# Splitting the set-up of a four-layer graph kernel into a part for the index columns and a part for the biases

## The chip, the cores and the metric

The kernel runs on one core of a Trainium2 chip. The metric is the device time of one execution, in microseconds. Engines are named as the profile names them: PE (TensorE), DVE (VectorE), ACT (ScalarE), POOL (GpSimd), SP (SyncE, which here only issues transfers); SPq is a transfer issued by SP's queue. L1112 is line 1112 of the kernel before.

## The reference

`x` is 50,000 x 128, float32; there are 12,500 edges (`src`, `dst`, sorted by `dst`) with a relation each. Four graph layers run one after the other, each on `h = relu(layernorm(x))` and each added to `x`. What matters here is the first, a Chebyshev convolution done twice with biases `b1` and `b2`:

```python
w = (src != dst); deg = segment_sum(w, src, N)
dis = where(deg > 0, rsqrt(maximum(deg, 1)), 0)
norm = dis[src] * dis[dst] * w
def cheb(x, W0, W1, b):
    Tx1 = -segment_sum(norm[:, None] * x[src], dst, N)
    return x @ W0 + Tx1 @ W1 + b
h = relu(cheb(x, W1_0, W1_1, b1)); h = relu(cheb(h, W2_0, W2_1, b2))
```

The second layer is a GRU with messages, the third a FiLM layer over four relations with `h_bias`, the fourth a projection of neighbours and of the node itself with `b_neigh + b_self`.

## The kernel before

The work is in three phases (`first_phase`, `second_phase`, `third_phase`), each closed by a barrier of all engines. Every phase is a set of stages. A stage gives, for each engine, steps with a lag, and `weave` writes them out in the order of one list, `plan`; so every engine's instructions stand in a fixed order, and an engine that waits holds up all that stands behind it on its queue. Nodes are worked in 98 blocks of 512 rows (stage `n`), edges in 25 blocks of four tiles of 128 (`c.tiles` is 100).

The first phase's plan begins with `setup`, `deg`, `table`, `look`; node blocks are strewn in between them (14 over the 27 positions of `deg`, then about 1.3 for each position of `look`).

- `setup` (`Setup`, L936 to L1078). SP issues 28 loads and small stores (L955): four index columns of 128 x 100 words (`src_columns`, `dst_columns`, `dst_before`, `dst_long_before`) first, then further index tiles, four weights, five bias rows spread over 128 partitions, gate biases, and zeros. Apart from its last wait (L975), this is SP's own pace. POOL fills constants and then waits for `ready` (L1003). DVE waits until all loads of that one semaphore have landed (L1016), works up the index columns (L1019 to L1036; `src_row` is the list of rows to gather), and then splits four bias rows each into three bf16 parts (L1039 to L1060, eight instructions a bias, each waiting for the one before it). The last DVE instruction, `spread` (L1062), a flag on whether the destinations are sorted, raises `ready`. PE, ACT and POOL all wait for `ready` before anything else.
- `deg` (`Degrees`). POOL gathers the source rows of the edges, four indirect transfers a block into a ring of seven blocks (L1112); SP, two positions later, writes each block to `s_x0` (L1121, `keep`). DVE makes one-hot tiles of the source and destination numbers (L1133, L1139) and PE sums them into degrees (L1149).
- `table` (`Table`). DVE, PE and SP turn the degrees into a table of degree and slot for each node; its last DVE instruction is L1186, its store is L1231 on SP, behind the last `keep`. POOL waits for the store.
- `look` (`Look`). POOL looks up degree and slot of both ends of every edge, 200 indirect transfers (L1286); the first edge stage (`s0a`) runs beside it.

A flag read from `spread` (`spread_on`) guards paths for unsorted destinations; with these inputs they aren't taken. Two lines carry the order around the change:

```python
dve.wait_ge(self.loaded, 16 * self.loads)      # L1016, all loads
pool.wait_ge(self.ready, 1)                    # L1003, all of DVE's set-up
```

Of the kernel before, what the change touches and what calls it, by code (L numbers as in the profile page):

```python
# [110 lines left out]
def tiles(ap, width=P):  # L111
    return ap.rearrange("p (t d) -> p t d", d=width)
# [823 lines left out]
class Setup(Stage):  # L936


    def __init__(self, w, c, args, scratch, bank):
        self.w, self.c, self.args, self.nc, self.count, self.bank = w, c, args, w.nc, 1, bank  # L940
        self.loaded, self.zeroed, self.filled, self.split, self.flagged, self.summed, self.ready, self.pooled = (
            w.sem(f"set_{n}") for n in ("loaded", "zeroed", "filled", "split", "flagged", "summed", "ready", "pooled"))
        self.loads = 0
        self.zero = scratch(P)
        self.part_i = scratch(4 * c.tiles, I32)
        self.high, self.rest = scratch(P), scratch(P)
        self.thirds = [w.sb(f"set_third{k}", [P, P], BF16) for k in range(3)]
        self.flag, self.some, self.away = scratch(2 * c.tiles), scratch(1), scratch(c.tiles)

    def sync(self, sp):  # L950
        c, args = self.c, self.args

        def run(b):
            def load(out, source):
                sp.dma_start(out, source).then_inc(self.loaded, 16)  # L955
                self.loads += 1

            for name in ("src_columns", "dst_columns", "dst_before", "dst_long_before"):
                load(c.columns[name][:, :], args[name])
            load(c.halo[:, :], args["dst_halo"])  # L960
            for name in ("dst_side", "dst_side_before"):
                load(c.columns[name][:, :], args[name])
            c.load_weights(load, args, ("W1_0", "W1_1", "W2_0", "W2_1"))
            for name in ROWS:
                load(c.rows[name][:, :], args[name].rearrange("(a n) -> a n", a=1).to_broadcast([P, P]))
            for col, at in ((c.g_ih, args["b_ih"]), (c.g_hh, args["b_hh"])):
                for g in range(3):
                    load(col[:, g:g + 1], at[g * P:(g + 1) * P].rearrange("(p a) -> p a", a=1))
            load(c.b1_col[:, :], args["b1"].rearrange("(p a) -> p a", a=1))
            sp.wait_ge(self.zeroed, 1)  # L970
            load(c.msg[0:HALO, :], self.zero[0:HALO, :])
            for at in range(c.wide, c.slots, P):
                load(c.d_x2[at:at + P, :], self.zero[0:min(P, c.slots - at), :])
                load(c.d_u[at:at + P, :], self.zero[0:min(P, c.slots - at), :])
            sp.wait_ge(self.loaded, 16 * self.loads)  # L975
# [3 lines left out]
    def gpsimd(self, pool):  # L979
        nc, c = self.nc, self.c  # L980

        def run(b):
# [20 lines left out]
            pool.wait_ge(self.ready, 1)  # L1003
# [3 lines left out]
    def vector(self, dve):  # L1007
        nc, c = self.nc, self.c

        def run(b):  # L1010
# [5 lines left out]
            dve.wait_ge(self.loaded, 16 * self.loads)  # L1016
            dve.wait_ge(self.pooled, 1)
            src, dst = c.columns["src_columns"], c.columns["dst_columns"]
            for k, col in enumerate((src, dst)):  # L1019
# [3 lines left out]
            nc.vector.tensor_scalar(c.src_row[:, :], src[:, :], c.nodes - 1, None, ALU.min)  # L1023
            nc.vector.tensor_scalar(c.side_row[0:SIDE, :], c.columns["dst_side"][:, :], c.nodes - 1, None, ALU.min)
            nc.vector.tensor_scalar(c.slot_at[:, :], dst[:, :], 2.0, 1.0, ALU.mult, ALU.add)
            nc.vector.tensor_copy(c.dst_value[:, :], dst[:, :])
            nc.vector.tensor_copy(c.unit_rows[:, :], c.unit_rows_f[:, :])
            nc.vector.tensor_tensor(self.flag[:, 0:T], dst[:, :], c.columns["dst_before"][:, :], ALU.is_lt)
            nc.vector.tensor_tensor(self.flag[:, T:2 * T], dst[:, :], c.columns["dst_long_before"][:, :], ALU.is_equal)
            nc.vector.tensor_tensor(c.b_last[:, :], c.rows["b_neigh"][:, :], c.rows["b_self"][:, :], ALU.add).then_inc(self.split, 1)  # L1030
            dve.wait_ge(self.split, 1)
# [4 lines left out]
            nc.vector.tensor_tensor(c.part[:, 0:T], self.part_i[:, 0:T], self.away[:, :], ALU.add).then_inc(self.flagged, 1)  # L1036
            dve.wait_ge(self.flagged, 2)
            n = 1
            for name, row in (("b1", c.rows["b1"]), ("b2", c.rows["b2"]), ("h_bias", c.rows["h_bias"]), ("b_last", c.b_last)):  # L1039
                left = row  # L1040
                for k in range(3):
                    nc.vector.tensor_copy(self.thirds[k][:, :], left[:, :]).then_inc(self.split, 1)
                    n += 1
                    dve.wait_ge(self.split, n)
                    if k < 2:
                        to = (self.high, self.rest)[k]
                        nc.vector.tensor_tensor(to[:, :], left[:, :], self.thirds[k][:, :], ALU.subtract).then_inc(self.split, 1)
                        n += 1
                        dve.wait_ge(self.split, n)
                        left = to  # L1050
                nc.vector.tensor_scalar(self.high[:, :], self.thirds[0][:, :], c.thirds[:, 0:1], None, ALU.mult).then_inc(self.split, 1)
                dve.wait_ge(self.split, n + 1)
                nc.vector.scalar_tensor_tensor(self.rest[:, :], self.thirds[1][:, :], c.thirds[:, 1:2], self.high[:, :], ALU.mult,
                                               ALU.add).then_inc(self.split, 1)
                dve.wait_ge(self.split, n + 2)
                nc.vector.scalar_tensor_tensor(tiles(c.bias[name]), self.thirds[2][:, :].unsqueeze(1).to_broadcast([P, TPB, P]),
                                               c.thirds[:, 2:3], self.rest[:, :].unsqueeze(1).to_broadcast([P, TPB, P]), ALU.mult,
                                               ALU.add).then_inc(self.split, 1)
                n += 3
                dve.wait_ge(self.split, n)  # L1060
# [13 lines left out]
    def scalar(self, act):  # L1074
# [3 lines left out]
        return [(0, run)]  # L1078

# [75 lines left out]
class Table(Stage):  # L1155
# [3 lines left out]
    def __init__(self, w, c, e, degrees, rooms, spare, regs):  # L1159
# [68 lines left out]
    def sync(self, sp):  # L1228
        def run(b):
            sp.wait_ge(self.link, 4)  # L1230
            sp.dma_start(self.c.table.rearrange("(p n) k -> p (n k)", p=P), self.row[:, :]).then_inc(self.stored, 16)  # L1231
            with sp.If(self.c.spread_on(sp, "sp", self.regs) != 0):
# [8 lines left out]
    def gpsimd(self, pool):  # L1241
        nc, c = self.nc, self.c

        def run(b):
            pool.wait_ge(self.stored, 16)
            with pool.If(c.spread_on(pool, "pool", self.regs) != 0):
# [1042 lines left out]
def first_phase(nc, c, args, x, dram):  # L2289
    with Bench(nc, "a") as w:  # L2290
# [22 lines left out]
        st["setup"] = Setup(w, c, args, set_room.take, spare)  # L2313
        st["deg"] = Degrees(w, c, e, hot_room.take, x, dram.s_x0)
        st["table"] = Table(w, c, e, st["deg"], (table_room, late_room), spare, regs)
# [23 lines left out]
        for name, i in woven(chain, len(places("n", st["n"])), "n", "d0b"):  # L2339
            if name == "late":  # L2340
                plan.append(("s0a", ahead + E + i))
            else:
                plan.append((name, i))
            if name == "table":
                plan += [("s0a", k) for k in range(ahead)]
# [166 lines left out]
```

## Time and profile before

| | |
|---|---|
| median of 3 runs | 2830.15 us (2826.34 to 2831.71) |
| the profiled execution's own time | 2838.78 us |
| its span, first to last instruction | 2837.1 us |
| busy share: PE, DVE, ACT, POOL | 81%, 77%, 62%, 44% |
| mean granted clock of TensorE | 0.934 |
| DMA over the span | 488 MB, mean 172 GB/s |

All times in views are from the start of the span. Busy shares are means over stages with different limits, so what a change in one stage is worth has to be read in that stage: a timeline shows each instruction with the idle time of its engine before it and what ended that idle time, a table of windows shows how full each engine is in a stretch, and a list of waits shows who waited for whom in total.

### The profile page before, as it was taken

Reading aid. Unit: us, or ns where it says so; the run is one execution under the profiler, and the core shown is the slowest. Engines: PE = TensorE matmul, PEld = TensorE weight load, DVE = VectorE, ACT = ScalarE, POOL = GpSimd, SP = SyncE. Lnnn points to the kernel's source line nnn. Section 1 sums busy time; section 2 is a strip of 40 time slices with the busy share of each in tenths; the row PEclk is TensorE's granted clock in tenths of the full one; section 3 lists DMA queues with packets and bytes.
Section 4 is the critical chain, followed back from the end, with each engine's and each line's share of the span. In section 5 each row is a group of like instructions: output and inputs, shape, how many; then the busy total and the mean of one; then the engine's idle time right before and its main releaser. Section 6 shows DMA issues by size and latency. Waiting matters only on the chain. (4 is left out here: it accounts for less than half of the span.)

```text
span 2837.1 us, 51941 instructions
## 1 busy us (share of the span) xinstructions
PE 2300.5 (81%) x14790; PEld 1879.2 (66%) x14940; DVE 2198.7 (77%) x8441; ACT 1748.4 (62%) x4440; POOL 1238.8 (44%) x1193
## 2 busy tenths in 40 slices
PE   3647776888889768899999999289999998877663
PEld 0246665777779745667777666178899997766653
DVE  7858877876678469998888999578888878887541
ACT  0236765885567467765555566256666658899741
POOL 4767776735700188421211122466444000165176
PEclk9978987999999799999999999689999999999887
DMA  3456666998999945454444443334444339854672
GB/s 79 122 169 194 197 181 200 277 297 246 304 251 295 263 122 177 160 172 129 144 134 138 127 150 134 123 99 129 133 133 132 104 101 267 258 159 143 169 201 70
DMA packets 626104, 488.23 MB, mean 172 GB/s; under 512 B 51242, under 2 KB 514597, under 8 KB 625812
## 3 DMA queue, kind: packets, MB, share of 16 engines
q1 hardware_dynamic: 593044, 453.29, 53.7%
q0 software_dynamic: 32768, 31.53, 4.8%
q8 instruction: 124, 2.03, 0.3%
q14 instruction: 168, 1.38, 0.2%
HBM read 291.59 MB, written 213.95 MB: 178 GB/s over the span
## 5 line engine op out<-in xcount | busy, mean ns | idle before, releaser
L234 POOL TENSOR_TENSOR b_g_ln_rstd<-b_g_ln_var,minus_half 128x4 f32<-128x4 f32 x126 | 155.0, 1230 | 490.1 <-DVE b_g_ln_var L218 490.1
L246 ACT ACTIVATE c_n_hn<-c_n_x,c_n_ln_shift,c_n_ln_rstd 128x128 f32<-128x128 f32 x784 | 327.1, 515 | 0.2 <-issue 0.2
L447 POOL DMA_INDIRECT c_arena<-d_x,at_src x100 | 99.9, 999 | 305.6 <-DMA c_arena<-s_x 279.7
L447 POOL DMA_INDIRECT b_e_x<-d_x,at_src x100 | 112.0, 1120 | 222.3 <-DMA b_e_x<-s_x 194.8
L1760 ACT ACTIVATE b_g_zn<-b_p_y,b_g_ln_rstd 128x128 f32<-128x128 f32 x504 | 144.1, 372 | 102.6 <-POOL b_g_ln_rstd L234 102.6
L1819 PE MATMUL b_p_y<-b_center,b_g_eT 128*128 128x128 f32 x1008 | 198.9, 279 | 5.7 <-DVE b_g_eT L1657 5.7
L1820 PE MATMUL b_p_y<-b_center,b_g_nT 128*128 128x128 f32 x1008 | 195.8, 276 | 0.0
L2147 PE MATMUL c_n_t<-ident,c_n_hn 128*128 128x128 f32 x784 | 121.0, 278 | 92.1 <-ACT c_n_hn L246 48.4
L2041 PE MATMUL c_p_f<-c_w_w_film,c_arena 128*128 128x256 f32 x800 | 176.8, 379 | 0.0
L1819 PEld LDWEIGHTS b_p_y<-b_center,b_g_eT 128*128 128x128 f32 x1008 | 152.8, 190 | 31.8 <-DVE b_g_eT L1657 28.3
L1741 ACT ACTIVATE b_g_zT<-b_p_z,g_all 128x512 f32<-128x512 f32 x126 | 85.2, 676 | 143.0 <-PE b_p_z L1803 75.2
L194 DVE BATCH_NORM_STATS2 c_n_ln_stats<-c_n_x 128x6 f32<-128x128 f32 x784 | 160.9, 278 | 12.0 <-DMA c_n_x<-n_x 11.8
L2127 ACT ACTIVATE c_n_hT<-c_n_t 128x512 f32<-128x512 f32 x196 | 120.9, 617 | 79.4 <-PE c_n_t L2147 79.4
L246 ACT ACTIVATE a_n_hn<-a_n_x,a_n_ln_shift,a_n_ln_rstd 128x128 f32<-128x128 f32 x392 | 160.4, 483 | 7.4 <-DVE a_n_ln_shift L240 7.4
L2041 PEld LDWEIGHTS c_p_f<-c_w_w_film,c_arena 128*128 128x128 f32 x800 | 150.1, 190 | 19.4
L246 ACT ACTIVATE a_n_h<-a_n_y,a_n_ln_shift,a_n_ln_rstd 128x128 f32<-128x128 f32 x392 | 160.4, 482 | 0.0
L2147 PEld LDWEIGHTS c_n_t<-ident,c_n_hn 128*128 128x128 f32 x784 | 90.5, 143 | 101.6 <-issue 98.2
L1944 DVE SCALAR_TENSOR_TENSOR c_arena<-c_arena 128x512 f32<-128x512 int32 x200 | 124.9, 686 | 40.8 <-ACT c_arena L1977 40.8
L633 PE MATMUL a_e_p_y<-a_w_W,a_e_hT 128*112 128x128 f32 (+1 forms) x848 | 151.0, 294 | 2.7 <-DVE a_e_y L506 1.2
L1820 PEld LDWEIGHTS b_p_y<-b_center,b_g_nT 128*128 128x128 f32 x1008 | 152.5, 190 | 0.0
L1923 POOL DMA_INDIRECT c_arena<-d_x,at_src x100 | 107.4, 1074 | 101.4 <-DMA c_arena<-n_x,src_row 78.5
L1914 POOL DMA_INDIRECT c_arena<-n_x,src_row x100 | 108.6, 1086 | 97.6 <-DVE c_arena L1952 60.0
(283 smaller groups left out, 7415.6 us busy)
## 6 DMA issues: line engine op xcount, KB each, us to landing
n_x<-a_n_y SPq DMA_DIRECT2D x98, 256.0 KB, 4.4
n_h<-a_n_h SPq DMA_DIRECT2D x98, 256.0 KB
b_g_h<-n_h SPq DMA_DIRECT2D x98, 256.0 KB, 2.9
b_g_x<-n_x SPq DMA_DIRECT2D x98, 256.0 KB, 3.7
n_x<-b_g_y SPq DMA_DIRECT2D x98, 256.0 KB, 2.0
c_n_x<-n_x SPq DMA_DIRECT2D x98, 256.0 KB, 3.3
a_n_x<-in_x SPq DMA_DIRECT2D x97, 256.0 KB, 4.4
out<-c_n_y SPq DMA_DIRECT2D x97, 256.0 KB
```

Of the source, the lines that this page charges most:

```text
L194: last = self.nc.vector.bn_stats(self.m.stats[0:self.rows, b % self.depth, t], x[:, t])
L234: self.nc.gpsimd.tensor_tensor(self.part(self.m.rstd, b)[:, 0], self.part(self.m.var, b)[:, 0], minus_half[0:self.rows, :], ALU.pow).then_ ...
L246: last = self.nc.scalar.activation(out[:, t], x[:, t], ACT.Relu, bias=self.column(self.m.shift, b, t), scale=self.column(self.m.rstd, b, t))
L447: nc.gpsimd.indirect_dma_start(out=self.x(b)[:, t], out_offset=None, in_=table, in_offset=bass.IndirectOffsetOnAxis(ap=column(b * TPB + t) ...
L633: last = nc.tensor.matmul(to, self.hT(b)[:, self.cols(t)], self.update, start=False, stop=t == TPB - 1)
L1760: last = nc.scalar.activation(self.zn[0:n, i % self.GD, t], self.p_y[i % 2][0:n, t * P:(t + 1) * P], ACT.Copy, scale=self.ln.m.rstd[0:n, i ...
L1819: nc.tensor.matmul(to, self.eT[:, i % self.ED, part], c.center[:, :], start=True, stop=False)
L1820: last = nc.tensor.matmul(to, self.nT[:, i % self.ND, part], c.center[:, :], start=False, stop=True)
L1944: last = nc.vector.scalar_tensor_tensor(self.hm[k][:, q], self.rel[:, b % self.DR], float(q), self.hT[k][:, b % self.DH], ALU.is_equal, AL ...
L2041: last = nc.tensor.matmul(self.p_f[:, t * 2 * P:(t + 1) * 2 * P], self.hm[1][:, q, t * P:(t + 1) * P], c.weights["w_film"][:, q * 2 * P:(q ...
L2127: nc.scalar.activation(self.hT[k][:, b % self.DH], self.p_t[:, :], ACT.Copy).then_inc(self.hT_ready[k], 1)
L2147: last = nc.tensor.transpose(self.p_t[:, t * P:(t + 1) * P], self.hn[k][:, b % self.DN, t], c.ident[:, :])
```

## The change

The set-up is taken apart. The four index columns get a semaphore of their own (`columns_in`); DVE waits for it alone, computes `src_row` as its first instruction and raises `rowed`, for which POOL now waits in the place of `ready`. `side_row`, `b_last` and the splitting of the biases leave the set-up and become a stage `Biases` of four positions, in the order b2, b1, h_bias, b_last. Position 0 stands behind `deg` position 3; there DVE waits for all other loads, and POOL and PE wait for the first bias. Positions 1 to 3 stand behind `table` and before the first five positions of `s0a`; PE waits for each. SP no longer waits for its loads at the end of the set-up. `Table` waits for the set-up's `ready` on SP and POOL before it reads the flag. The arithmetic is the same.

```diff
@@ Setup.sync
-            for name in ("src_columns", "dst_columns", "dst_before", "dst_long_before"):
-                load(c.columns[name][:, :], args[name])
+            for name in COLUMNS:
+                sp.dma_start(c.columns[name][:, :], args[name]).then_inc(self.columns_in, 16)
...
-            sp.wait_ge(self.loaded, 16 * self.loads)
@@ Setup.gpsimd
-            pool.wait_ge(self.ready, 1)
+            pool.wait_ge(self.rowed, 1)
@@ Setup.vector
-            dve.wait_ge(self.loaded, 16 * self.loads)
-            dve.wait_ge(self.pooled, 1)
+            dve.wait_ge(self.columns_in, 16 * len(COLUMNS))
             src, dst = c.columns["src_columns"], c.columns["dst_columns"]
+            nc.vector.tensor_scalar(c.src_row[:, :], src[:, :], c.nodes - 1, None, ALU.min).then_inc(self.rowed, 1)
             for k, col in enumerate((src, dst)):
...
-            nc.vector.tensor_scalar(c.src_row[:, :], src[:, :], c.nodes - 1, None, ALU.min)
-            nc.vector.tensor_scalar(c.side_row[0:SIDE, :], c.columns["dst_side"][:, :], c.nodes - 1, None, ALU.min)
+            nc.vector.tensor_tensor(self.flag[:, 0:T], dst[:, :], c.columns["dst_before"][:, :], ALU.is_lt)
+            nc.vector.tensor_tensor(self.flag[:, T:2 * T], dst[:, :], c.columns["dst_long_before"][:, :], ALU.is_equal).then_inc(self.cut, 1)
...
-            nc.vector.tensor_copy(c.unit_rows[:, :], c.unit_rows_f[:, :])
-            nc.vector.tensor_tensor(self.flag[:, 0:T], dst[:, :], c.columns["dst_before"][:, :], ALU.is_lt)
-            nc.vector.tensor_tensor(self.flag[:, T:2 * T], dst[:, :], c.columns["dst_long_before"][:, :], ALU.is_equal)
-            nc.vector.tensor_tensor(c.b_last[:, :], c.rows["b_neigh"][:, :], c.rows["b_self"][:, :], ALU.add).then_inc(self.split, 1)
-            dve.wait_ge(self.split, 1)
+            dve.wait_ge(self.cut, 1)
...
             nc.vector.tensor_tensor(c.part[:, 0:T], self.part_i[:, 0:T], self.away[:, :], ALU.add).then_inc(self.flagged, 1)
+            dve.wait_ge(self.pooled, 1)
+            nc.vector.tensor_copy(c.unit_rows[:, :], c.unit_rows_f[:, :])
             dve.wait_ge(self.flagged, 2)
-            n = 1
-            for name, row in (("b1", c.rows["b1"]), ("b2", c.rows["b2"]), ("h_bias", c.rows["h_bias"]), ("b_last", c.b_last)):
...
@@ new
+class Biases(Stage):
+    NAMES = ("b2", "b1", "h_bias", "b_last")
...
+        def run(b):
+            name = self.NAMES[b]
+            if b == 0:
+                dve.wait_ge(self.setup.loaded, 16 * self.setup.loads)
+                nc.vector.tensor_scalar(c.side_row[0:SIDE, :], c.columns["dst_side"][:, :], c.nodes - 1, None, ALU.min)
+                nc.vector.tensor_tensor(c.b_last[:, :], c.rows["b_neigh"][:, :], c.rows["b_self"][:, :], ALU.add).then_inc(self.split, 1)
+                settled()
+            left = c.b_last if name == "b_last" else c.rows[name]
...
+            dve.wait_ge(self.ready, b + 1)
+
+    def gpsimd(self, pool):
+        def rows_ready(b):
+            if b == 0:
+                pool.wait_ge(self.ready, 1)
+        return [(0, rows_ready)]
+
+    def tensor(self, pe):
+        def wait(b):
+            pe.wait_ge(self.ready, b + 1)
+        return [(0, wait)]
@@ Table.sync, behind the store L1231
+            sp.wait_ge(self.setup.ready, 1)
@@ Table.gpsimd, behind the wait for the store
+            pool.wait_ge(self.setup.ready, 1)
@@ first_phase
+            if name == "deg" and i == 3:
+                plan.append(("biases", 0))
             if name == "table":
+                plan += [("biases", k) for k in range(1, st["biases"].count)]
                 plan += [("s0a", k) for k in range(ahead)]
```

## Rows read from the trace of the kernel before

**Rows 1.** Windows over the first phase (start:end, length, then busy us by engine)

```profile
core 0: us, PE busy (x) PEld busy (x) DVE busy (x) ACT busy (x) POOL busy (x), PEclk, DMA share, GB/s
0.00:31.00 31.00, 0.19 (x2) 0.09 (x2) 14.66 (x56) 0.00 (x0) 3.40 (x18) 1.00 0.22 48
31.00:90.00 59.00, 37.55 (x126) 9.36 (x128) 58.43 (x191) 7.02 (x16) 46.23 (x42) 0.94 0.38 108
...
300.00:440.00 140.00, 102.31 (x649) 89.43 (x658) 111.92 (x510) 91.69 (x248) 107.69 (x107) 0.85 0.60 173
...
500.00:600.00 100.00, 83.02 (x603) 73.71 (x609) 78.38 (x390) 77.40 (x213) 71.51 (x74) 0.93 1.03 291
```

**Rows 2.** Groups of POOL instructions, 0 to 200 us, then 200 to 470 us

```profile
L1112 POOL DMA_INDIRECT a_e_x<-in_x,src_row x100 | 107.7, 1077 | 57.2 <-issue 30.2 <-DVE spread L1062 27.0
...
L1286 POOL DMA_INDIRECT at_src<-table,a_src_columns x92 | 93.7, 1019 | 28.0 <-issue 28.0
```

**Rows 3.** Timeline of the set-up (start us, duration us, instruction, idle before it)

```profile
2.21 0.43 SPq L955 DMA_DIRECT2D a_dst_long_before<-in_dst_long_before  x1
...
13.41 0.43 SPq L955 DMA_DIRECT2D d_u<-a_e_msg  x1
...
15.44 0.21 DVE L1020 TENSOR_SCALAR a_e_msg<-a_src_columns 128x100 int32<-128x100 int32 x1 [14.21 <-DMA d_u<-a_e_msg]
...
17.08 0.28 DVE L1030 TENSOR_TENSOR a_b_last<-a_r_b_neigh,a_r_b_self 128x128 f32<-128x128 f32 x1
...
18.14 0.26 DVE L1036 TENSOR_TENSOR a_part<-a_e_msg 128x100 f32<-128x100 int32 x1
...
21.36 0.23 DVE L1042 CAST a_set_third<-a_r_b 128x128 bf16<-128x128 f32 x1
...
24.30 0.23 DVE L1042 CAST a_set_third<-a_r_h_bias 128x128 bf16<-128x128 f32 x1
...
30.16 0.15 DVE L1062 CAST spread<-a_spare 1x1 int32<-1x1 f32 x1
...
31.27 1.94 POOL L1112 DMA_INDIRECT a_e_x<-in_x,src_row  x1 [27.02 <-DVE spread L1062]
```

**Rows 4.** Windows over the third and fourth microsecond

```profile
2.00:3.00 1.00, 0.00 (x0) 0.00 (x0) 0.00 (x0) 0.00 (x0) 1.00 (x5) 1.00 0.53 100
3.00:4.00 1.00, 0.00 (x0) 0.00 (x0) 0.00 (x0) 0.00 (x0) 1.00 (x3) 1.00 0.57 118
```

**Rows 5.** Timeline, start of the degrees' stage

```profile
31.44 2.41 DVE L1139 TENSOR_SCALAR a_e_xr<-a_count_row,a_part 128x512 bf16<-128x512 f16 x8
...
44.39 1.28 DVE L1133 TENSOR_TENSOR a_e_xr<-a_count_row,a_part 128x512 bf16<-128x512 f16 x2
...
55.24 1.00 POOL L1112 DMA_INDIRECT a_e_x<-in_x,src_row  x1 [0.30 <-issue]
```

**Rows 6.** Waits, 30 to 170 us (total us, times, longest)

```profile
DVE a_n_ln_stats L194 <- DMA a_n_x<-in_x: 13.9, 6, 6.3
```

**Rows 7.** Timeline, end of the degrees' stage to the first look-up

```profile
152.88 0.87 DVE L194 BATCH_NORM_STATS2 a_n_ln_stats<-a_n_x 128x6 f32<-128x128 f32 x4 [6.30 <-DMA a_n_x<-in_x]
...
164.44 0.69 DVE L1186 SCALAR_TENSOR_TENSOR a_e_window<-a_e_window,a_e_p_y 128x512 int32<-128x512 f32 x1 [4.18 <-PE a_e_p_y L1222]
...
168.15 1.00 POOL L1112 DMA_INDIRECT a_e_x<-in_x,src_row  x1 [0.30 <-issue]
172.98 0.37 SPq L1121 DMA_DIRECT2D s_x<-a_e_x  x1
173.40 0.51 SPq L1231 DMA_DIRECT2D table<-a_e_window  x1
...
178.42 0.87 DVE L194 BATCH_NORM_STATS2 a_e_ln_stats<-a_e_x 128x6 f32<-128x128 f32 x4 [13.29 <-DMA a_e_x<-s_x]
...
178.72 0.99 POOL L1286 DMA_INDIRECT at_src<-table,a_src_columns  x1 [9.57 <-issue]
```

**Rows 8.** Source view, last instruction of the first phase

```profile
L1485 ACT ACTIVATE total<-a_acc x1: 171/171/171, 970.2 to 970.2; 128x1 f32<-128x1 f32 x1
```

More of the change, by code:

```diff
@@ L940, in __init__ @@
         self.w, self.c, self.args, self.nc, self.count, self.bank = w, c, args, w.nc, 1, bank
-        self.loaded, self.zeroed, self.filled, self.split, self.flagged, self.summed, self.ready, self.pooled = (
-            w.sem(f"set_{n}") for n in ("loaded", "zeroed", "filled", "split", "flagged", "summed", "ready", "pooled"))
+        self.columns_in, self.loaded, self.zeroed, self.filled, self.rowed, self.cut, self.flagged, self.summed, self.ready, self.pooled = (
+            w.sem(f"set_{n}") for n in ("columns", "loaded", "zeroed", "filled", "rowed", "cut", "flagged", "summed", "ready", "pooled"))
         self.loads = 0
@@ L1036, in run @@
             nc.vector.tensor_tensor(c.part[:, 0:T], self.part_i[:, 0:T], self.away[:, :], ALU.add).then_inc(self.flagged, 1)
+            dve.wait_ge(self.pooled, 1)
+            nc.vector.tensor_copy(c.unit_rows[:, :], c.unit_rows_f[:, :])
             dve.wait_ge(self.flagged, 2)
-            n = 1
-            for name, row in (("b1", c.rows["b1"]), ("b2", c.rows["b2"]), ("h_bias", c.rows["h_bias"]), ("b_last", c.b_last)):
[L1040 to L1060, printed above, removed]
             dve.wait_ge(self.summed, 1)
@@ L1078, in scalar, with __init__, vector, settled @@
         return [(0, run)]
+class Biases(Stage):
+    NAMES = ("b2", "b1", "h_bias", "b_last")
+    def __init__(self, w, c, setup, scratch):
+        self.c, self.nc, self.count, self.setup = c, w.nc, len(self.NAMES), setup
+        self.high, self.rest = scratch(P), scratch(P)
+        self.thirds = [w.sb(f"bias_third{k}", [P, P], BF16) for k in range(3)]
+        self.split, self.ready = (w.sem(f"bias_{n}") for n in ("split", "ready"))
+        self.last = 0
+    def vector(self, dve):
+        nc, c = self.nc, self.c
+        def settled():
+            self.last += 1
+            dve.wait_ge(self.split, self.last)
+        def run(b):
[6 more added lines that the diff above has]
+            left = c.b_last if name == "b_last" else c.rows[name]
+            for k in range(3):
+                nc.vector.tensor_copy(self.thirds[k][:, :], left[:, :]).then_inc(self.split, 1)
+                settled()
+                if k < 2:
+                    to = (self.high, self.rest)[k]
+                    nc.vector.tensor_tensor(to[:, :], left[:, :], self.thirds[k][:, :], ALU.subtract).then_inc(self.split, 1)
+                    settled()
+                    left = to
+            nc.vector.tensor_scalar(self.high[:, :], self.thirds[0][:, :], c.thirds[:, 0:1], None, ALU.mult).then_inc(self.split, 1)
+            settled()
+            nc.vector.scalar_tensor_tensor(self.rest[:, :], self.thirds[1][:, :], c.thirds[:, 1:2], self.high[:, :], ALU.mult,
+                                           ALU.add).then_inc(self.split, 1)
+            settled()
+            nc.vector.scalar_tensor_tensor(tiles(c.bias[name]), self.thirds[2][:, :].unsqueeze(1).to_broadcast([P, TPB, P]),
+                                           c.thirds[:, 2:3], self.rest[:, :].unsqueeze(1).to_broadcast([P, TPB, P]), ALU.mult,
+                                           ALU.add).then_inc(self.ready, 1)
+            dve.wait_ge(self.ready, b + 1)
+        return [(0, run)]
+    def gpsimd(self, pool):
[7 more added lines that the diff above has]
+        return [(0, wait)]
@@ L1155, with __init__ @@
 class Table(Stage):
-    def __init__(self, w, c, e, degrees, rooms, spare, regs):
+    def __init__(self, w, c, e, setup, degrees, rooms, spare, regs):
+        self.setup = setup
         self.w, self.c, self.e, self.nc, self.count, self.degrees, self.spare, self.regs = w, c, e, w.nc, 1, degrees, spare, regs
@@ L2313, in first_phase @@
         st["setup"] = Setup(w, c, args, set_room.take, spare)
+        st["biases"] = Biases(w, c, st["setup"], set_room.take)
         st["deg"] = Degrees(w, c, e, hot_room.take, x, dram.s_x0)
-        st["table"] = Table(w, c, e, st["deg"], (table_room, late_room), spare, regs)
+        st["table"] = Table(w, c, e, st["setup"], st["deg"], (table_room, late_room), spare, regs)
         st["look"] = Look(w, c, st["table"], regs)
```

2 lines of the change are left out of this document (removed).

## The prediction

> **What bounds the kernel now.** I read the windows of the first phase first, because the change touches nothing behind it. In the first 31 us PE, ACT and POOL are all but empty and DVE works 14.66 us; from 31 us on DVE is full (58.43 of 59 us) and POOL works 46.23 us [rows 1]. The reader is to see a stretch of set-up in which nothing else runs. The timeline says why: DVE starts on the columns at 15.44, when the last of all loads has landed, and ends at 30.16 with `spread`; POOL, idle for 27 us behind exactly that instruction, starts its first gather at 31.27 [rows 3].
>
> Then I ask which engine carries that start to the end of the phase. POOL's 100 gathers take 1077 ns each and 0.30 us between them, 107.7 + 30.2 = 137.9 us, and 31.27 + 137.9 = 169.2: the last ends at 168.15 + 1.00 = 169.15 [rows 2, 3, 7]. So POOL never waits in this stage. The table's row is ready on DVE at 164.44 + 0.69 = 165.13, but SP can only store it after the last `keep`, at 173.40, because SP waits until 172.98 for the last gather [rows 7]. POOL, not DVE, sets when the table is stored, with 7.9 us to spare; the look-ups then start at 178.72. They are POOL's again: 107.69 of 140 us busy [rows 1], 1.0 us busy and 0.30 between, back to back. So from 31 us to the end of the look-ups POOL sets the pace, and engines that run in a fixed order follow it. Behind them come transfers (DMA share 1.03 from 500 to 600 us) and a barrier after 970.2 us [rows 1, 8]. Nothing there depends on the clock time at which it begins, so a start that is earlier by t should end the phase earlier by t, and phases two and three only move.
>
> **The change part by part.**
>
> *Where POOL starts.* The fourth column load is issued at 2.21 [rows 3]. In the third and fourth microsecond the engines move 100 + 118 = 218 KB [rows 4], and the four columns are 4 x 51 KB = 205 KB, so their bytes are over by about 3.9. The landing itself isn't shown. From below: the last set-up transfer is issued at 13.41 and the engine waiting for it starts at 15.44, 2.03 later [rows 3], which gives 4.24. From above: the last gather ends at 169.15 and SP sees it at 172.98, 3.83 later [rows 7], which gives 6.04. I take 4.6, near the lower end, since it is the same queue and the same sort of load. Then `src_row`, the same shape as L1020, 0.21 us, and POOL's own start after a wait, 31.27 - (30.16 + 0.15) = 0.96 us [rows 3]. First gather: 4.6 + 0.21 + 0.96 = 5.8, bounds 5.4 to 7.2. Against 31.27 it is 25.5 us earlier, bounds 24.1 to 25.9.
>
> *DVE's set-up.* From 15.44 to 18.14 + 0.26 it takes 2.96 us; `side_row` goes (twelve instructions of that sort start between 15.44 and 17.08, so 0.14 each) and so does `b_last` (0.28); `spread` (0.15) and some 0.2 for the pass over PE come behind it [rows 3]. `deg` begins on DVE at 4.6 + 2.96 - 0.42 + 0.35 = 7.5 in place of 30.16 + 0.15 = 30.3, 22.8 earlier. `unit_rows` only moves.
>
> *Bias 0 after `deg` position 3.* The four positions of `deg` take 44.39 - 30.31 = 14.1 us [rows 3, 5], so DVE comes to it at 21.6. It needs all loads; they had landed at 15.44 [rows 3], and I leave them some us more, since gathers now run beside them. One bias is 24.30 - 21.36 = 2.94 us, with `side_row` and `b_last` 3.4: done at 25.0. Queued behind POOL's wait for it is the 17th gather, and SP's `keep` and node loads behind that. It was at 55.24, 23.97 after the first, so now at 29.8 [rows 3, 5]. POOL's wait costs nothing, with 4.7 us to spare; if the cover were gone, each us late would be a us on the end. PE's wait costs nothing, since its next input comes from DVE behind bias 0.
>
> *DVE is now later against POOL.* 44.39 - 25.0 = 19.4 us earlier, against POOL's 25.5: 6.1 us late. What hides it is DVE's own idle time in the stage, 13.9 us in six waits for node loads that SP issues behind its `keep`s, at POOL's pace, 6.30 of them in the last wait alone [rows 6, 7]. So the table's row should be ready at 165.13 - 25.5 = 139.6; with none of it hidden 145.7, still before SP can store it (172.98 - 25.5 = 147.5).
>
> *Biases 1 to 3 in the gap.* DVE idles 13.29 us there, until 178.42 [rows 7]. 3 x 2.94 = 8.8 us from 139.6 ends at 148.4, and the next DVE work is due at 178.42 - 25.5 = 152.9: 4.5 us to spare. In the late case (145.7) they end at 154.5, 1.6 late, and POOL's look-ups don't wait for them. I take nothing; bound 1.6. PE waits for these biases with nothing to do but that work.
>
> *SP and ACT.* Without its last wait SP issues the first node load at about 13.9 in place of 15.44; nobody needs it for tens of us. ACT and PE are let go at 7.5 and have no input before. `Table`'s waits for `ready` are long satisfied. No work is added beyond waits.
>
> *Sum.* 25.5 us. The profiled execution took 2838.78, so 2813.3 for one like it; it is 8.6 above the median of the runs, and a shift doesn't depend on that, so the median goes to 2830.15 - 25.5 = 2804.7, a ratio of 0.991. With the bounds, 24.1 - 1.6 = 22.5 to 25.9: 2804.3 to 2807.7; the three runs before lie 5.4 us apart, so 2801 to 2811 is the forecast's own range.
>
> **Gathers beside DVE.** A gather that starts at 31.27, beside L1139 (eight instructions in 2.41 us, 0.30 each), takes 1.94 us; the one at 55.24 takes 1.00 [rows 3, 5]. Over all 100 that excess is 107.7 - 100 = 7.7 us; in the look-ups the mean is 1019 ns [rows 2]. The Trainium skill ("SBUF — State Buffer", Who interferes with whom) says that a DVE copy, cast or tensor_scalar in a two-port mode keeps GpSimd from writing descriptors until it ends; by that rule the DVE work that now runs beside gathers (2.9 us of set-up and 3.4 of bias 0) costs POOL at most 6.3, and the time would be 2811.0. The trace agrees that there is a cost, but the eight instructions took 2.41 us and one gather lost 0.94.
>
> **The rivals.**
>
> *Part of it is lost to collisions.* POOL and DVE are shifted against each other, and collisions double: another 7.7 us. 25.5 - 7.7 = 17.8, time 2812.4. For it: the first gather. Against: the one-hot work is the same beside the same gathers.
>
> *More than forecast.* The same, the other way: with DVE waiting less evenly the 7.7 us vanish, or node work falls better: up to 33 us, time 2797. Against: DVE stays full.
>
> *The change doesn't do what it says.* The column loads land with the rest, or POOL stands at bias 0 because the other loads are late. To come within 5.7 us, the first gather would have to start after 25.6, or bias 0 end after 29.8 + 19.8 = 49.6. The bytes by 4.0 us [rows 4] speak against the one, 15.44 [rows 3] against the other. Time 2830.
>
> *Slower.* Every POOL transfer from here to the end of the look-ups, 300 of them, runs into DVE work as a result of the new phase between the engines. It decides when they lose over 25.5 + 5.7 = 31.2 us, 0.104 each, or 33 collisions as hard as the first gather's. At 0.15 each, 45 us, 19.5 net: 2850. Against: the look-ups now show 0.019 each [rows 2].
>
> **How the numbers follow.** Forecast 0.72; part lost 0.13; more 0.06; no effect 0.04; slower 0.05. I predict 2804.7. The range takes in the forecast's own, the part-lost case and almost the upper gain: 2798 to 2813. A measurement of this kernel tells 0.2% (5.7 us) from no change. Faster 0.72 + 0.13 + 0.06 = 0.91, within 0.2% 0.04, slower 0.05.
>
> **What the profile after would show.** First gather at 5.4 to 7.2; first one-hot on DVE near 7.5; bias 0 ending near 25, and the 17th gather near 29.8 with 0.30 before it, not more; last gather ending near 143.7; the table stored near 148, biases 1 to 3 on DVE before that or around it; first look-up near 153.2; first phase ending near 944.7. The prediction is wrong if POOL waits at bias 0, if its gathers grow beyond 1.15 us in the mean, or if the 25 us seen at the first look-up are not there at the end of the phase: then something behind the look-ups runs at a pace of its own.

## The result and the profile after

The changed kernel takes 2804.47 us (2799.77 to 2810.3, four runs) against 2830.88 us for the kernel before (2826.34 to 2831.71, four runs): a ratio of 0.9905 with a 95% interval of [0.9882, 0.9929], 26.4 us less. The profiled execution took 2804.73, its span is 2803.0.

The set-up in the timeline of the changed kernel, answering to [rows 3, 5]; L1015 is `src_row`, L1143 the gather, L1093 the last instruction of bias 0:

```profile
4.14 0.21 DVE L1015 TENSOR_SCALAR src_row<-a_src_columns 128x100 int32<-128x100 int32 x1 [2.91 <-DMA a_dst_long_before<-in_dst_long_before]
...
5.32 1.69 POOL L1143 DMA_INDIRECT a_e_x<-in_x,src_row  x1 [1.06 <-DVE src_row L1015]
...
6.56 0.14 DVE L1034 CAST spread<-a_spare 1x1 int32<-1x1 f32 x1
...
23.51 0.75 DVE L1093 SCALAR_TENSOR_TENSOR a_bias_b<-a_bias_third,a_thirds,a_e_msg 128x512 bf16<-128x512 bf16 x1
...
28.77 2.13 POOL L1143 DMA_INDIRECT a_e_x<-in_x,src_row  x1 [0.30 <-issue]
```

The columns are in at 4.14, when DVE's wait ends; the first gather is at 5.32 where it was at 31.27, and `spread` at 6.56 where it was at 30.16. Bias 0 ends at 23.51 + 0.75 = 24.26. The 17th gather starts at 28.77 with the usual 0.30 us before it: POOL's wait for bias 0 costs nothing. The stretch that was empty is now full (window: start and end, length, busy us of PE, PEld, DVE, ACT and POOL, granted clock, DMA share, GB/s):

```profile
6.00:31.00 25.00, 14.10 (x44) 3.51 (x44) 24.52 (x74) 0.00 (x0) 20.00 (x17) 0.93 0.51 136
```

DVE works 24.52 of 25 us and POOL 20.00, where before POOL worked 3.40 of the first 31 us and PE 0.19 [rows 1]. The end of the degrees' stage, answering to [rows 7]; L1218 is the table's row, L1152 and L1263 are SP's store of gathered rows and of the table, L1320 the look-up:

```profile
139.77 0.69 DVE L1218 SCALAR_TENSOR_TENSOR a_e_window<-a_e_window,a_e_p_y 128x512 int32<-128x512 f32 x1 [4.46 <-PE a_e_p_y L1254]
...
143.23 1.00 POOL L1143 DMA_INDIRECT a_e_x<-in_x,src_row  x1 [0.30 <-issue]
143.84 0.41 DVE L1081 CAST a_bias_third<-a_r_b 128x128 bf16<-128x128 f32 x1 [3.39 <-issue]
...
147.96 0.37 SPq L1152 DMA_DIRECT2D s_x<-a_e_x  x1
...
148.37 0.51 SPq L1263 DMA_DIRECT2D table<-a_e_window  x1
...
152.05 0.75 DVE L1093 SCALAR_TENSOR_TENSOR bias_b_last<-a_bias_third,a_thirds,a_e_msg 128x512 bf16<-128x512 bf16 x1
...
153.64 0.87 DVE L194 BATCH_NORM_STATS2 a_e_ln_stats<-a_e_x 128x6 f32<-128x128 f32 x4 [0.83 <-DMA a_e_x<-s_x]
153.74 1.00 POOL L1320 DMA_INDIRECT at_src<-table,a_src_columns  x1 [9.51 <-issue]
```

The last gather ends at 144.23, SP sees it at 147.96 and stores the table at 148.37; the first look-up is at 153.74, 24.98 us earlier than before. The row was ready at 139.77 + 0.69 = 140.46, 7.9 us before its store: POOL sets the pace here as it did before. The biases fit into the gap, but between the row and bias 1 DVE stands 3.39 us for nothing that the profile shows, so they end at 152.80 and DVE's idle time before the edge stage is 0.83 us. DVE's waits for node loads, answering to [rows 6], and the gathers, answering to [rows 2]:

```profile
DVE a_n_ln_stats L194 <- DMA a_n_x<-in_x: 8.7, 3, 6.6
```

```profile
L1143 POOL DMA_INDIRECT a_e_x<-in_x,src_row x100 | 108.7, 1087 | 31.3 <-issue 29.9 <-DVE src_row L1015 1.1 <-DVE a_bias_b L1093 0.3
```

The waits went from 13.9 to 8.7 us: DVE, now later against POOL, gave up 5.2 us of idle time. The size differs from profile to profile, the direction doesn't: 13.9 and 19.3 us (e9) in the kernel before, 8.7, 11.7 (e5) and 6.2 (e11) in the changed one. The gathers take 1087 ns in the mean, 1077 before. Last, the first phase's last instruction, answering to [rows 8]:

```profile
L1519 ACT ACTIVATE total<-a_acc x1: 171/171/171, 937.0 to 937.0; 128x1 f32<-128x1 f32 x1
```

It is 33.2 us earlier, not 25.0. Of the 8.2 us between, the question is whether they belong to the change. One figure speaks against it: the profiled execution of the kernel before took 2838.78 us, 7.9 above its median of 2830.88, and that of the changed kernel 0.3 above its own.

### The profile page after: what moved, and what is told of

It reads as the page before. It is cut to its first block and busy times, and to the rows that moved or that the text cites. A ratio compares the mean times of both kernels' runs of the same rounds, so it can differ in the third digit from the quotient of the medians.

```text
span 2803.0 us, 52096 instructions
## 1 busy us (share of the span) xinstructions
PE 2307.9 (82%) x14940; PEld 1874.9 (67%) x14940; DVE 2197.2 (78%) x8441; ACT 1748.6 (62%) x4440; POOL 1238.8 (44%) x1193
## 5 line engine op out<-in xcount | busy, mean ns | idle before, releaser
L1853 PEld LDWEIGHTS b_p_y<-b_center,b_g_eT 128*128 128x128 f32 x1008 | 152.6, 190 | 33.6 <-DVE b_g_eT L1691 30.0
L194 DVE BATCH_NORM_STATS2 c_n_ln_stats<-c_n_x 128x6 f32<-128x128 f32 x784 | 160.8, 277 | 11.6 <-DMA c_n_x<-n_x 11.4
L1948 POOL DMA_INDIRECT c_arena<-n_x,src_row x100 | 108.7, 1087 | 97.9 <-DVE c_arena L1986 60.2
L458 POOL DMA_INDIRECT out<-c_arena,write_at x112 | 105.6, 942 | 104.1 <-DVE c_arena L508 71.2
```

The source lines that it names most:

```text
L194: last = self.nc.vector.bn_stats(self.m.stats[0:self.rows, b % self.depth, t], x[:, t])
L458: nc.gpsimd.indirect_dma_start(out=self.scatter, out_offset=bass.IndirectOffsetOnAxis(ap=self.c.write_at[0:self.rows, i:i + 1], axis=0), i ...
L1853: nc.tensor.matmul(to, self.eT[:, i % self.ED, part], c.center[:, :], start=True, stop=False)
```

## The experiments

**Theory A**, the prediction's: POOL's transfers set the pace from the first gather to the last look-up, and DVE has idle time to give. **Rival B**: DVE's own work sets it, and the moved biases bring the gain. **Rival C**: the changed kernel gains something behind the look-ups as well. Runs with an interval are compared with the kernel before on the same chip: 2836.74 us beside e1 to e4, 2832.61 beside e5 to e7.

**e1, POOL early and nothing else.** In the kernel before:

```diff
+            dve.wait_ge(self.columns_in, 16 * len(COLUMNS))
+            nc.vector.tensor_scalar(c.src_row[:, :], src[:, :], c.nodes - 1, None, ALU.min).then_inc(self.rowed, 1)
             dve.wait_ge(self.loaded, 16 * self.loads)
...
-            pool.wait_ge(self.ready, 1)
+            pool.wait_ge(self.rowed, 1)
```

> The kernel before with one part of the change: the index columns have their own semaphore, src_row is DVE's first instruction and POOL waits for it alone; all else, the splitting of the four biases above all, stays in the set-up. Theory A (POOL's transfers set the pace, DVE has 13.9 us of idle time to give): first gather near 5.3, first one-hot still near 30.3, DVE without its waits for node loads, so the table's row near 165.1 - 13.9 = 151.2 and the first look-up near 156.7, 22 us earlier than before; time about 2809. Rival B (DVE's own work sets the pace, so it is the moved biases that bring the gain): DVE starts its one-hots where it did, first look-up near 178.7, time unchanged, 2830.

2813.11 us, ratio 0.991 [0.9896, 0.9923], 23.6 less. Groups of POOL's instructions, and the source view of the table's row and of the look-up (ns shortest/median/longest, first to last start):

```profile
L1114 POOL DMA_INDIRECT a_e_x<-in_x,src_row x100 | 114.6, 1146 | 31.3 <-issue 30.2 <-DVE src_row L1019 1.2
...
L1188 DVE SCALAR_TENSOR_TENSOR a_e_window<-a_e_window,a_e_p_y x1: 689/689/689, 148.7 to 148.7; 128x512 int32<-128x512 f32 x1
...
L1288 POOL DMA_INDIRECT at_src<-table,a_src_columns x100: 992/997/1438, 160.6 to 420.1; - x100
```

DVE starts its one-hots at 31.6, as late as ever, and yet nearly all of the gain is there; its waits for node loads are gone. B's prediction (no gain) fails. The first look-up is at 160.6, 3.9 us later than expected, and not through DVE, whose row was ready at 149.4 and stored, behind the last gather, at 154.4: the gathers take 1146 ns in place of 1077, 6.9 us in all.

**e2, the biases moved and nothing else.**

```diff
             dve.wait_ge(self.columns_in, 16 * len(COLUMNS))
+            dve.wait_ge(self.loaded, 16 * self.loads)
...
-            pool.wait_ge(self.rowed, 1)
+            pool.wait_ge(self.ready, 1)
```

> The other part alone: the biases are their own stage as in the changed kernel, but DVE waits for all loads again and POOL for the end of the set-up. Both engines then start when the loads are in: DVE's set-up from 15.4 to 18.3, first gather near 19.2, 12.1 us earlier than before. Theory A: first look-up near 166.7, time 12 less, 2818. Rival B: DVE's one-hots start 12 earlier but bias 0 (3.4) stands among them, first look-up near 170, time 2821 to 2822. Of use above all for the sum: 22 alone and 12 alone against 25 together would show that both parts cut the same wait.

2820.7 us, ratio 0.9948 [0.9934, 0.9961], 16.0 less. Source view of gather and look-up:

```profile
L1144 POOL DMA_INDIRECT a_e_x<-in_x,src_row x100: 992/997/2981, 19.5 to 156.5; - x100
...
L1321 POOL DMA_INDIRECT at_src<-table,a_src_columns x100: 992/997/1297, 167.5 to 426.6; - x100
```

The first gather comes 11.8 us earlier, the first look-up at 167.5, 11.2 earlier; the time fell by 4.8 us more than that. Alone the parts give 23.6 and 16.0, together 22 to 26 (the two medians of the changed kernel): they cut the same wait, and the early columns cut nearly all of it.

**e3, all four biases behind position 3 of the degrees' stage.**

```diff
-                plan.append(("biases", 0))
+                plan += [("biases", k) for k in range(st["biases"].count)]
...
-                plan += [("biases", k) for k in range(1, st["biases"].count)]
```

> The changed kernel with all four biases behind the fourth position of the degrees' stage, none in the gap behind the table: DVE has 8.8 us more to do before the table. Theory A: DVE's waits for node loads, 8.7 us in the changed kernel, shrink by that much; the table's row is ready near 140.5 to 141.5 against a store at 148.4, the first look-up stays at 153.7, time within 2 us of the changed kernel, 2804. Rival B: the table's row, the first look-up and the end come 8.8 later, 2813.

2809.73 us, ratio 0.9902 [0.9886, 0.9917]; the changed kernel stood at 0.9905 and 0.9918. Timeline on DVE (a wait for a node load, then the table's row) and the look-up:

```profile
131.98 0.87 DVE L194 BATCH_NORM_STATS2 a_n_ln_stats<-a_n_x 128x6 f32<-128x128 f32 x4 [4.51 <-DMA a_n_x<-in_x]
...
142.85 0.69 DVE L1218 SCALAR_TENSOR_TENSOR a_e_window<-a_e_window,a_e_p_y 128x512 int32<-128x512 f32 x1 [3.47 <-PE a_e_p_y L1254]
...
L1320 POOL DMA_INDIRECT at_src<-table,a_src_columns x100: 992/997/1307, 157.9 to 417.4; - x100
```

DVE has 8.8 us more to do ahead of the table and the row is ready at 143.54, 2 us later than expected; the store follows the last gather at 152.6. The first look-up moved from 153.7 to 157.9, but with gathers of 1121 ns: the last of them starts at 146.7 in place of 143.2, 3.5 of the 4.2 us. B asked for 8.8 through the row, and the row was 9 us ahead of its store. The gap behind the table wasn't needed for the gain. Beside e1, in the same rounds, e3 takes 3.4 us less, with intervals that overlap.

**e4, the table ahead of SP's last two stores.** The last two positions of `deg` hold only these stores:

```diff
-            else:
+            elif name != "deg" or i < E:
                 plan.append((name, i))
...
             if name == "table":
+                plan += [("deg", k) for k in range(E, len(places("deg", st["deg"])))]
```

> The changed kernel with the table's position ahead of the last two positions of the degrees' stage, which hold only SP's last two stores of gathered rows: SP stores the table when DVE has its row (near 140.5) and doesn't first wait for the last gather to land (148.0). Theory A: the store lands near 145.5, the first look-up starts near 146 in place of 153.7, and as POOL sets the pace to the end of the look-ups the time falls by 7.7 more, 2796 to 2798. Rival B (DVE sets the pace, or the first edge blocks' loads do, which still come behind the last stores): first look-up earlier, but the end of the phase within 2 us of the changed kernel, 2804.

2800.1 us, ratio 0.9873 [0.9857, 0.9889], 36.6 less. Timeline:

```profile
141.77 0.69 DVE L1218 SCALAR_TENSOR_TENSOR a_e_window<-a_e_window,a_e_p_y 128x512 int32<-128x512 f32 x1 [4.87 <-PE a_e_p_y L1254]
...
142.48 0.32 SPq L1263 DMA_DIRECT2D table<-a_e_window  x1
...
144.16 5.96 SPq L1152 DMA_DIRECT2D s_x<-a_e_x  x2
144.78 1.00 POOL L1143 DMA_INDIRECT a_e_x<-in_x,src_row  x1 [0.30 <-issue]
...
147.76 0.99 POOL L1320 DMA_INDIRECT at_src<-table,a_src_columns  x1 [1.98 <-issue]
```

The table is stored as soon as DVE has it, two stores of gathered rows follow, and the first look-up is at 147.76 with the last gather's end at 145.78. In this profile, though, that isn't carried to the end of the phase:

```profile
L1519 ACT ACTIVATE total<-a_acc x1: 171/171/171, 939.9 to 939.9; 128x1 f32<-128x1 f32 x1
```

The changed kernel's three profiles have 937.0, 943.5 (e5) and 935.0 (e11) there. The profiled execution of e4 took 2806.61, 6.5 us above the median of its five. So the profile by itself doesn't decide against B; what speaks for a gain at the end are the times, 2800.1 against 2809.73 of e3 in the same rounds, with intervals that still touch ([0.9857, 0.9889] and [0.9886, 0.9917]).

**e5, the changed kernel again**, beside e6 and e7.

> The changed kernel as it is, on the chip and in the rounds of the next two kernels. First look-up at 153.7 within 2 us (a few gathers more or fewer that last 2 to 3 us in place of 1 move it), 25 us less than the kernel before by theory A. Rival C, that the changed kernel gains something of its own behind the look-ups as well (in the first pair of profiles 25.0 us at the first look-up had become 33.2 at the end of the phase): 33 us less.

2810.31 us, ratio 0.9918 [0.9901, 0.9936], 22.3 less. POOL's gathers and the look-ups:

```profile
L1143 POOL DMA_INDIRECT a_e_x<-in_x,src_row x100 | 112.2, 1122 | 31.4 <-issue 29.9 <-DVE src_row L1015 1.3 <-DVE a_bias_b L1093 0.3
...
L1320 POOL DMA_INDIRECT at_src<-table,a_src_columns x100: 992/997/1290, 158.2 to 416.9; - x100
```

The first look-up lies 4.5 us behind that of the first profile, 3.5 of it in the gathers (112.2 against 108.7 us). The interval leaves out C's 33 us (0.988).

**e6, POOL's branch ahead of its wait for the store.**

```diff
-            pool.wait_ge(self.stored, 16)
             pool.wait_ge(self.setup.ready, 1)
             with pool.If(c.spread_on(pool, "pool", self.regs) != 0):
+                pool.wait_ge(self.stored, 16)
...
+            pool.wait_ge(self.stored, 16)
```

> The changed kernel with POOL's read of the flag and its branch over the untaken path placed ahead of the wait for the table's store. Theory A: what of the time between the landing of the store and the first look-up is spent in reading and branching goes; the first look-up near 152.3 in place of 153.7, time 1 to 2 us less than the changed kernel. Rival: the branch costs nothing, since POOL's queue runs ahead; no change at the first look-up.

2807.79 us, ratio 0.9906 [0.9891, 0.9921]. Timeline, the store and the first look-up:

```profile
154.33 0.51 SPq L1263 DMA_DIRECT2D table<-a_e_window  x1
...
158.38 0.99 POOL L1321 DMA_INDIRECT at_src<-table,a_src_columns  x1 [8.64 <-DMA table<-a_e_window]
```

From the store's start to the first look-up 4.05 us, where the changed kernel takes 153.74 - 148.37 = 5.37 (5.36 in e5, 5.38 in e11): reading the flag and branching had stood 1.3 us on the path. Where the look-up begins is hidden by longer gathers again (158.38). 2.5 us less than e5 is within the intervals.

**e7, table first, and the branch ahead of the wait on POOL and SP** (the edits of e4 and e6, and on SP the guarded loads ahead of the table's store).

> The table's position ahead of SP's last two stores, and on POOL and SP the flag read and the branch passed before the wait for the table. Theory A: first look-up bound by the last gather's end (145 to 146) and the landing of the table, near 146.5; first edge blocks' loads on SP 1.5 to 2 earlier too; time 7 less than the changed kernel in the same rounds, 32 less than the kernel before. Rival B (the edge blocks, not the look-ups, set the pace behind the table): less than 2 below the changed kernel.

2802.04 us, ratio 0.9889 [0.9874, 0.9904]: 8.3 less than the changed kernel in the same rounds, 7 expected. Timeline:

```profile
143.77 0.33 SPq L1270 DMA_DIRECT2D table<-a_e_window  x1
...
146.69 1.00 POOL L1143 DMA_INDIRECT a_e_x<-in_x,src_row  x1 [0.30 <-issue]
...
148.17 1.00 POOL L1321 DMA_INDIRECT at_src<-table,a_src_columns  x1 [0.49 <-issue]
...
156.35 0.87 DVE L194 BATCH_NORM_STATS2 a_e_ln_stats<-a_e_x 128x6 f32<-128x128 f32 x4
```

Behind the last gather POOL idles 0.49 us where it idled 9.51. The first look-up is 1.7 us later than the expected 146.5, since the last gather ends at 147.69. All four executions (2796.81 to 2802.5) lie below the five of the changed kernel beside them (2805.07 to 2817.02), though the intervals against the kernel before overlap by 0.0003. This and e4 are the fastest kernels of the study; which of the two is faster isn't settled, they ran beside different baselines (0.9873 and 0.9889, intervals overlapping). Against e5 the first look-up comes 10.0 us earlier and the end of the phase 13.4 (930.1 against 943.5), while DVE's first work on an edge block comes only 1.7 earlier (156.35 against 158.06) and its work is the same. So rival B, which here has the edge blocks set the pace, doesn't account for the gain, and this is A's main proof. It is one pair of profiles.

**e8, the table's branch on DVE left out.** This kernel leaves out DVE's pairing of equal destinations for unsorted inputs, which these inputs don't take.

> The changed kernel without the table's branch on DVE for unsorted destinations (this leaves out DVE's pairing of equal destinations, which these inputs don't take). DVE stood 3.39 us between the table's row and the first instruction of bias 1, waiting for nothing that the profile shows. Theory: that is the read of the flag and the jump over some 300 instructions; without it bias 1 starts within 0.3 us of the row and the biases end near 149.4 in place of 152.8. Rival: it is a wait on something else and stays. Either way the first look-up stays near 153.7, since POOL doesn't wait for it.

2810.11 us, a single execution. Timeline on DVE (row, first and last instruction of biases 1 to 3) and the look-up:

```profile
139.51 0.69 DVE L1218 SCALAR_TENSOR_TENSOR a_e_window<-a_e_window,a_e_p_y 128x512 int32<-128x512 f32 x1 [3.52 <-PE a_e_p_y L1242]
140.11 0.22 DVE L1081 CAST a_bias_third<-a_r_b 128x128 bf16<-128x128 f32 x1
...
148.27 0.75 DVE L1093 SCALAR_TENSOR_TENSOR bias_b_last<-a_bias_third,a_thirds,a_e_msg 128x512 bf16<-128x512 bf16 x1
...
L1308 POOL DMA_INDIRECT at_src<-table,a_src_columns x100: 991/997/1392, 154.4 to 413.3; - x100
```

The 3.39 us are gone: the row ends at 140.20 and bias 1 has started at 140.11. Biases 1 to 3 end at 149.02. It was the flag's read and the jump over the untaken path, the two together; the first look-up, as expected, doesn't gain.

**e9, the kernel before again.**

> The kernel before as it is, for a second profile of it on the chip of the next two. First look-up near 178.7, and up to 4 later if some gathers last 2.5 to 3 us here as they do in other profiles; from the first look-up to the end of the phase 782 to 792 us, where the nine profiles so far lie (791.5 before, 783.3 changed). Theory A: no difference of size behind the look-ups between the kernels, so this one falls anywhere in that range; rival C (the changed kernel gains behind the look-ups too): 790 to 792 again.

2838.95 us, a single execution. Timeline around three gathers (L1133 and L1139 are the one-hots of 128x512, two tensor_tensor and eight tensor_scalar in a row), then the gathers as a group:

```profile
45.56 2.29 DVE L1139 TENSOR_SCALAR a_e_xr<-a_count_row,a_part 128x512 bf16<-128x512 f16 x8
46.21 0.99 POOL L1112 DMA_INDIRECT a_e_x<-in_x,src_row  x1 [0.30 <-issue]
...
48.55 1.27 DVE L1133 TENSOR_TENSOR a_e_xr<-a_count_row,a_part 128x512 bf16<-128x512 f16 x2
48.82 3.23 POOL L1112 DMA_INDIRECT a_e_x<-in_x,src_row  x1 [0.30 <-issue]
49.75 2.18 DVE L1139 TENSOR_SCALAR a_e_xr<-a_count_row,a_part 128x512 bf16<-128x512 f16 x8
...
52.35 3.00 POOL L1112 DMA_INDIRECT a_e_x<-in_x,src_row  x1 [0.30 <-issue]
53.05 2.18 DVE L1139 TENSOR_SCALAR a_e_xr<-a_count_row,a_part 128x512 bf16<-128x512 f16 x8
...
L1112 POOL DMA_INDIRECT a_e_x<-in_x,src_row x100 | 113.0, 1130 | 57.4 <-issue 30.2 <-DVE spread L1062 27.2
```

Two gathers last 3.23 and 3.00 us. Each starts beside L1133, is still open when the chain of L1139 begins, and ends with it: 49.75 + 2.18 = 51.93 against 52.05, and 53.05 + 2.18 = 55.23 against 55.35, 0.12 later both times. A gather that starts within such a chain isn't held to its end (46.21, 0.99 us; the longest such one of all these profiles takes 1.52). In the twelve profiles other than e10's, 31 gathers last over 1.8 us, one to five in each; all of them start beside L1133's pair and are open when the chain begins. Of these, 17 end 0.11 to 0.13 us behind the chain and 14 before its end, as the two in the kernel before do (31.27 + 1.94 = 33.21 against 31.44 + 2.41 = 33.85 [rows 3, 5]). What decides which gathers are caught stays open: the one at 44.63 starts 0.27 us behind its L1133, exactly as the one at 48.82 does, and takes 1.28. In this profile of the unchanged kernel the gathers take 113.0 us in place of 107.7, so these losses were no work of the change. Look-up and end of the phase:

```profile
L1286 POOL DMA_INDIRECT at_src<-table,a_src_columns x100: 993/1000/1111, 184.9 to 443.8; - x100
...
L1485 ACT ACTIVATE total<-a_acc x1: 171/171/171, 971.5 to 971.5; 128x1 f32<-128x1 f32 x1
```

971.5 - 184.9 = 786.6 us from the one to the other, not the 790 to 792 that C wanted.

**e10, the one-hots of 128x512 as tensor_tensor.**

```diff
-                    last = nc.vector.tensor_scalar(self.lo(i, k), c.count_row[:, :], column, None, ALU.is_equal)
+                    last = nc.vector.tensor_tensor(self.lo(i, k), c.count_row[:, :], column.to_broadcast([P, BLK]), ALU.is_equal)
```

(`column` stands for the slice of `c.part`, which is the same in both.)

> The changed kernel with the 200 one-hot instructions of 128x512 (0.30 us each, one tensor and a column) written as tensor_tensor with the column broadcast, which the profile shows at 0.67 us for this size: DVE has some 74 us more to do in the stage and becomes its bound, so the time says nothing; the durations of the gathers are what is looked at. Theory: a gather of 1.3 to 3 us is one that had to wait for a run of the fast form on DVE; without that form in the stage nearly all gathers take 1.00 us, the 100 together 100 to 102 in place of 108 to 114. Rival: they wait for DMA rings or for HBM, and the long ones stay.

2851.85 us, a single execution. Timeline (two pieces), and the gathers as a group:

```profile
41.88 12.41 POOL L1143 DMA_INDIRECT a_e_x<-in_x,src_row  x1 [0.30 <-issue]
42.50 4.90 DVE L1170 TENSOR_TENSOR a_e_xr<-a_count_row,a_part 128x512 bf16<-128x512 f16 x8
...
48.52 4.89 DVE L1170 TENSOR_TENSOR a_e_xr<-a_count_row,a_part 128x512 bf16<-128x512 f16 x8
...
53.34 0.86 DVE L194 BATCH_NORM_STATS2 a_n_ln_stats<-a_n_x 128x6 f32<-128x128 f32 x4
...
L1143 POOL DMA_INDIRECT a_e_x<-in_x,src_row x100 | 149.4, 1494 | 32.9 <-issue 29.9 <-DVE a_bias_b L1093 1.6 <-DVE src_row L1015 1.4
```

The theory fell in its second half. The gathers of 2 to 3 us are gone, but most now take 1.50 us (69 of the 100), and one, begun beside L1164 and caught by back-to-back runs on DVE from 42.50 to 53.41, takes 12.41. It ends at 54.29, 0.88 us behind the last one-hot and 0.09 behind the instruction after it (L194, which ends at 54.20). So it is DVE's work that holds a gather up, as supposed, since the edit changes nothing else, but this form does it too, and costs more in sum (149.4 us) than the fast one (107.7 to 114.6).

**e11, the changed kernel a third time**, beside e9.

> The changed kernel as it is, a third profile beside the second of the kernel before. Theory A: first look-up at 153.7 to 158.2, from there to the end of the phase 782 to 792.

2802.31 us, a single execution. Look-up and end of the phase:

```profile
L1320 POOL DMA_INDIRECT at_src<-table,a_src_columns x100: 992/997/1292, 153.2 to 412.0; - x100
...
L1519 ACT ACTIVATE total<-a_acc x1: 171/171/171, 935.0 to 935.0; 128x1 f32<-128x1 f32 x1
```

935.0 - 153.2 = 781.8 us. From the first look-up to the end of the phase the profiles thus show 791.5 and 786.6 before, 783.3, 785.3 and 781.8 changed, and 781.1 to 792.1 in the other kernels (e2 the least, e4 the most).

## Why the prediction was right

**The bound.** POOL was named as the engine that sets the pace to the end of the look-ups. e1 (DVE's one-hots as late as before, gain nearly whole), e3 (DVE 8.8 us more loaded, the row still ahead of its store) and e7 (POOL's idle time cut, 8.3 us gained with the same DVE work) show it, e7 the most plainly.

**Where POOL starts.** 5.8 with bounds 5.4 to 7.2; measured 5.32. The landing was the over-sized term: 4.14, and not even the lower bound (4.24) held it. POOL's start after the wait was 5.32 - 4.35 = 0.97, for which 0.96 was read.

**DVE.** One-hots from 7.5, measured 6.64; bias 0 done at 25.0, measured 24.26; the 17th gather at 29.8, measured 28.77; DVE 6.1 us later against POOL, measured (55.24 - 28.77) - (44.39 - 24.30) = 6.4. That this is paid out of waits for node loads was right: 13.9 became 8.7, and in e3 there was 4.51 left. The row came at 140.46, for which 139.6 was forecast.

**The gap.** The step that was mis-sized. The biases were to run from 139.6 to 148.4 with 4.5 us to spare; they ran from 143.84 to 152.80 with 0.83. The 3.39 us in front of them are DVE's branch (e8). The kernel before has the same branch behind the same row, so it must lie within the 13.29 us of idle time that its trace puts down to a load: idle time of an engine isn't all free to be filled. The time didn't suffer from it, since POOL's look-ups don't wait for these biases.

**The sum.** 25.5 us forecast. At the first look-up the first pair of profiles shows 24.98, but that pair is a lucky one: the kernel before has its first look-up at 178.7 and 184.9 (e9), the changed one at 153.7, 158.2 and 153.2, so single pairs give 20.5 to 31.7 and the means 26.8. The medians give 26.4 and 22.3. Single executions can't size it: on the chip of e9 to e11 the kernel before took 2828.83 and 2838.95, the changed one 2802.31. The forecast of 2804.7 lies 0.2 from the median, closer than the kernel repeats itself, so its nearness is partly luck. Part of the spread are gathers that last 2 to 3 us and come and go from profile to profile. The rival of collisions was thus real in kind, but the unchanged kernel has them too (113.0 us in e9), and the up to 6.3 us that the prediction put on gathers beside the new DVE work didn't show: 108.7, 112.2 and 107.9 us changed, 107.7 and 113.0 before.

**What stays open.** The first pair of profiles showed 8.2 us more gain behind the look-ups. Most of it need not be the change's: the profiled execution of the kernel before lay 7.9 us above its median, and not by the later phases, which took 2838.78 - 970.2 = 1868.6 us there and 2804.73 - 937.0 = 1867.7 in the changed kernel. The look-ups last as long in both (260.9 and 260.2 us from the first to the last); it is the stretch from the last of them to the first gather of the next part, the one full of transfers [rows 1], that varies: 218.2 and 215.0 us (e9) before, 212.2, 215.1 (e5) and 212.3 (e11) changed, 216.8 in e4. Two and three profiles can't settle the rest: a gain of up to 5 us there is neither shown nor excluded. Why e2 gained 16.0 where its first look-up moved by 11.2 is open too; there is no profile of the kernel before from its chip, and against e9's 184.9 it moved by 17.4.

## What to carry to other kernels

Ask of a set-up which of its results the pacing engine needs, and give those a semaphore of their own; e1 shows that an early start of the pacing engine is worth nearly all, and where the rest of the work goes hardly matters as long as it finds idle time. Then look at what the same engine waits for next: here a store that stood behind two unrelated ones in a queue (e4) and a branch behind a wait (1.3 us of the path in e6's profile) were together worth another 8 us (e7), with no work removed.

## What the runs showed of the hardware

- A flag's read and an untaken branch cost DVE 3.4 us where the branch jumps over 201 instructions and their waits (e8), and POOL 1.3 us (e6). The trace names no releaser for it: on DVE it is idle time put down to nothing (3.39), on POOL a part of the 9.51 us before the first look-up.
- A gather issued by POOL that is open when DVE begins a chain of fast one-hots can be held to the chain's end: 3.0 and 3.2 us in place of 1.0, ending 0.12 us after the chain (e9). It isn't a rule for every gather: 17 of the 31 long ones end so, the others are let through within the chain, and gathers that start within a chain take 1.0 in most cases and never more than 1.52. The Trainium skill ("SBUF — State Buffer", A bandwidth-pool intuition that's wrong) gives such a lock, released some 115 ns behind DVE's end; the 17 agree, at 0.11 to 0.13 us. The Trainium skill (the same page, Who interferes with whom) has a tensor_tensor hold up only GpSimd's reads and infers that descriptors aren't touched. In e10 the gathers took 1.50 us beside that form and one took 12.41, so these gathers are held by it; whether by way of descriptors or of the row numbers that a gather takes from `src_row` isn't shown.
